# Graph attention: one edge per node and source tile by one-hot matmuls, the rest by gathers

## The edit

The 24 full source tiles of 128 nodes get one slot each per node. Beside the pair scatter, `take_lanes` reads up to 64 edges of each node, takes for each source tile the last edge that comes from it, and turns these choices into one-hot matrices (PICK) that go to DRAM; the edges that are left over are packed into a new list (AIDX), and new block and half counts are made from the longest list of each tile. `attend` then works on three blocks of 8 picked slots per tile, whose rows TensorE fetches by one-hot matmuls from the table in SBUF, held as three bf16 parts, and after them on blocks of gathered rows from the shorter lists. The own row, too, is added from three bf16 parts; the weighted rows are made from the sums in PSUM, and the own right row is subtracted at the end. One gather instead of two brings a tile's own rows. `A` is written to DRAM in the first convolution and read back ahead of the second.

```diff
+    g["A_in"] = s.sem("A_in")
+    g["KEPT"] = s.dram("KEPT", [T, P, NP], BF16)
     return g
 
 
...
+            pool.wait_ge(starts_ready, 1)
+            for t in range(T):
+                at = bass.IndirectOffsetOnAxis(ap=start_i[:, t:t + 1], axis=0)
+                pool.indirect_dma_start(runs[:, t, :], None, g["src"].unsqueeze(1), at).then_inc(long_in, 16)
...
+                    sp.dma_start(g["AIDX"][:, bass.ds(u * S, S)],
+                                 gidx[:, t, :, 1:GB]).then_inc(slots_out, 16)
...
+
+            def take_lanes(t):
+
+                ln = Steps(dve, lane_steps, t * LANE_STEPS + 3)
+                run = runs[:, bass.ds(t, 1), :].squeeze(1)
+                ln.mark(dve.tensor_copy(srcf[:, :], run))
+                ln.mark(dve.tensor_scalar(hi_i[:, :], run, int(math.log2(P)), None, ALU.logical_shift_right))
...
+                                                  op0=ALU.mult, op1=ALU.add))
+                ln.after(dve.scalar_tensor_tensor(out=key[:, :], in0=place_row[:, :], scalar=degc[:, 0:1],
+                                                  in1=key[:, :], op0=ALU.is_le, op1=ALU.mult))
+                ln.after(dve.tensor_tensor(same[:, :, :], free_bcast(hi_f[:, :], LS, 0),
+                                           free_bcast(tile_row[:, :], 0, LW), ALU.is_equal))
+                ln.after(dve.tensor_tensor(masked[:, :, :], same[:, :, :], free_bcast(key[:, :], LS, 0), ALU.mult))
+                ln.after(dve.tensor_reduce(best[:, :], masked[:, :, :], AX.X, ALU.max))
+                ln.after(dve.tensor_scalar(some[:, :], best[:, :], 0.5, None, ALU.max))
+                ln.after(dve.tensor_tensor(same[:, :, :], masked[:, :, :], free_bcast(some[:, :], 0, LW), ALU.is_equal))
+                ln.after(dve.tensor_reduce(taken[:, :], same[:, :, :].rearrange("p s k -> p k s"), AX.X, ALU.max))
+                ln.after(dve.scalar_tensor_tensor(out=left_f[:, :], in0=taken[:, :], scalar=0.0, in1=key[:, :],
+                                                  op0=ALU.is_equal, op1=ALU.mult))
+                ln.after(dve.tensor_scalar(over[:, :], left_f[:, :], 0.0, 0.0, ALU.is_gt, ALU.add,
+                                           accum_out=left_count[:, :]))
+                ln.after(dve.tensor_copy(left_counts[:, bass.ds(t, 1)], left_count[:, :]))
+                for r in range(LW // 8):
+                    top = packed[:, 8 * r:8 * r + 8]
...
+                    wait_count(dve, lane_steps, ln.base + ln.n, g["v_turns"])
+                    ln.mark(dve.max(out=top, in_=left_f[:, :]))
+                    if r < LW // 8 - 1:
+                        wait_count(dve, lane_steps, ln.base + ln.n, g["v_turns"])
+                        ln.mark(dve.match_replace(out=left_f[:, :], in_to_replace=top, in_values=left_f[:, :],
+                                                  imm_value=0.0))
...
+                wait_count(dve, lists_out, t * 32 + 1, g["v_turns"])
+                ln.after(dve.tensor_scalar(listed[:, :], packed_i[:, :], int(math.log2(LW)), None,
+                                           ALU.logical_shift_right))
+                dve.sem_inc(lists_ready, 1)
...
+                wait_count(dve, picks_turned, t * NB + NB, g["v_turns"])
+                for i in range(LS):
+                    ln.mark(dve.tensor_scalar(lane_pick[:, i, :], g["iota_b"][:, :], code[:, i:i + 1], None,
+                                              ALU.is_equal))
+                ln.wait()
+                dve.sem_inc(lane_picks_ready, 1)
...
+            def count_left():
+
+                en = Steps(dve, end_steps)
+                dve.wait_ge(lane_steps, T * LANE_STEPS + 3)
+                dve.sem_inc(lacks_ready, 1)
+                dve.sem_inc(left_ready, 1)
+                dve.wait_ge(left_turned, 1)
+                en.after(dve.tensor_reduce(most_left[:, :], bank(g, 5)[0:T, 0:P], AX.X, ALU.max))
...
                 assert st.n == T_STEPS
-                dve.sem_inc(g["v_turns"], 1)
+                take_lanes(t)
                 with dve.Fori(0, rounds) as r:
                     st = Steps(dve, sup_steps, (base + r) * U_STEPS)
                     st.mark(dve.memset(acc[:, 0, :], -BIG))
...
                 rounds, base = sizes(pe, t)
...
                     mm.then_inc(counts_ready, 1)
+            pe.wait_ge(left_ready, 1)
+            pe.transpose(bank(g, 5)[0:T, 0:P], left_counts[:, :], g["ident"][:, :]).then_inc(left_turned, 1)
+            pe.wait_ge(left_ready, 2)
...
+            def store_lanes(t, base):
+
+                for b in range(NB):
+                    wait_count(act, picks_turned, t * NB + NB + b + 1, g["act_turns"])
+                    if b == 0:
+                        wait_count(act, picks_out, t * 16 + 1, g["act_turns"])
+                    act.copy(pick[:, b * A1B * P:(b + 1) * A1B * P], turned_picks(b)[:, :]).then_inc(picks_copied, 1)
+                wait_count(act, picks_copied, t * NB + 2 * NB, g["act_turns"])
+                act.dma_start(g["PICK"][bass.ds(t, 1)].squeeze(0), pick[:, :]).then_inc(picks_out, 16)
+                wait_count(act, lists_ready, t + 1, g["act_turns"])
+                second = act.value_load(g["info"][0:1, 9, bass.ds(t, 1)], min_val=1, max_val=U + T - 1)
+                act.dma_start(g["AIDX"][:, bass.ds(base * S, S)], listed[:, 0:S]).then_inc(lists_out, 16)
+                act.dma_start(g["AIDX"][:, bass.ds(second * S, S)], listed[:, S:LW]).then_inc(lists_out, 16)
...
                 rounds, base = sizes(act, t)
+                store_lanes(t, base)
                 with act.Fori(0, rounds) as r:
                     with act.Fori(0, rounds) as q:
...
+            if own_degree:
+                sp.wait_ge(diag_ready, T)
+                for t in range(T):
+                    sp.dma_start(g["KEPT"][t], A[:, t, :]).then_inc(kept, 16)
...
@@ -1202,12 +1404,18 @@
...
+        if restore:
+            @block.sync
+            def _(sp):
+                for t in range(T):
...
+                st.after(dve.tensor_copy(pieces[1], some))
+                st.after(dve.tensor_tensor(pieces[2], some, pieces[1], ALU.subtract))
             groups(dve, body)
 
 
...
             own_rows(0)
             with pool.Fori(0, T) as t:
-                blocks, before = sizes_of(pool, g, t)
-                halves = halves_of(pool, g, t)
+                blocks, before = list_sizes(pool, g, t)
+                halves = list_halves(pool, g, t)
+                wait_count(pool, nid_in, t * 16 + 32, g["pool_turns"])
+                wait_count(pool, tile_done, t + 1, g["pool_turns"])
+                wait_count(pool, own_in, t * 16 + 16, g["pool_turns"])
+                with pool.If((t & 2) < 1):
+                    with pool.If((t & 1) < 1):
+                        own_rows(1)
...
+            def z_bank(n, i, w):
+
+                return g["banks"][:, bass.ds((n & 1) * nb + i, 1), 0:w * wd].squeeze(1)
+
+            def start_with_own(out, t, w):
+
+                for i in range(3):
+                    row = own_thirds[:, bass.ds(t & 1, 1), i, :].to_broadcast([P, w, wd])
+                    pe.matmul(out, g["ident_b"][:, :], row, start=(i == 0), stop=False, skip_group_check=True)
+
+            def add_picked(t, n, b):
+
+                if b == 0:
+                    wait_count(pe, own_split, t + 1, g["pe_turns"])
+                    wait_count(pe, pick_in, t * 16 + 16, g["pe_turns"])
+                wait_count(pe, z_free, n + 1, g["pe_turns"])
+                for i, (k, w) in enumerate(groups):
+                    out = z_bank(n, i, w)
+                    start_with_own(out, t, w)
+                    for c in range(w):
+                        at = b * B + k + c
+                        for third in range(3):
+                            mm = pe.matmul(out[:, c * wd:(c + 1) * wd],
+                                           pick[:, bass.ds(t & 1, 1), at * P:(at + 1) * P].squeeze(1),
+                                           thirds[:, at, third, :], start=False, stop=(c == w - 1 and third == 2),
+                                           skip_group_check=True)
+                    mm.then_inc(z_ready, 1)
...
+            def add_listed(t, n, m, both_halves):
...
                 wait_count(pe, z_free, n + 1, g["pe_turns"])
                 for i, (k, w) in enumerate(groups):
-                    out = g["banks"][:, bass.ds((n & 1) * nb + i, 1), 0:w * wd].squeeze(1)
-                    pe.matmul(out, g["ident"][:, :], G[:, bass.ds(n & (RING - 1), 1), k:k + w, :]
-                              .rearrange("p a k w -> p (a k w)"), start=True, stop=False)
-                    row = own[:, bass.ds(t & 1, 1), 1, :].to_broadcast([P, w, wd])
-                    pe.matmul(out, g["ident"][:, :], row, start=False, stop=True).then_inc(z_ready, 1)
+                    out = z_bank(n, i, w)
+                    start_with_own(out, t, w)
+                    pe.matmul(out, g["ident"][:, :], G[:, bass.ds(m & (RING - 1), 1), k:k + w, :]
```

(154 more changed lines are left out.)

257 lines of the change are left out of this document (189 added, 68 removed).

## The computation

```python
def _gatv2_conv(x, src, dst, Wl, bl, Wr, br, att, bias, Hh, Cc):
    s, d = _add_self_loops(src, dst)
    xl = (x @ Wl + bl).reshape(N, Hh, Cc)
    xr = (x @ Wr + br).reshape(N, Hh, Cc)
    e = jax.nn.leaky_relu(xl[s] + xr[d], NEG_SLOPE)
    logits = jnp.einsum('ehc,hc->eh', e, att)
    m = jax.ops.segment_max(logits, d, num_segments=N)
    a = jnp.exp(logits - m[d])
    denom = jax.ops.segment_sum(a, d, num_segments=N)
    a = a / (denom[d] + 1e-16)
    out = jax.ops.segment_sum(xl[s] * a[:, :, None], d, num_segments=N)
    return out.reshape(N, Hh * Cc) + bias
...
h = jnp.maximum(_layernorm(x, axis=-1), 0.0)
x = x + _L0_gnn_ref(h, edge_index, ...)   # SSG conv, then the two attentions
h = jnp.maximum(_layernorm(x, axis=-1), 0.0)
x = x + _L1_gnn_ref(h, edge_index, ...)   # three GCN convs with the same edge counts
h = jnp.maximum(_layernorm(x, axis=-1), 0.0)
x = x + _L2_gnn_ref(h, edge_index, edge_weight)
h = jnp.maximum(_layernorm(x, axis=-1), 0.0)
x = x + _L3_gnn_ref(h, edge_index, edge_attr_64, ...)
```

## Baseline

| | before |
|---|---|
| median of 3 runs | 6670.43 us (6659.77 to 6672.2) |
| profiled execution, its own time | 6675.32 us |
| its span in the trace | 6673.5 us |
| PE busy | 2351.8 us (35%) |
| DVE busy | 2695.2 us (40%) |
| ACT busy | 830.4 us (12%) |
| POOL busy | 3914.7 us (59%) |
| mean granted TensorE clock | 0.64 of full speed |

### One profiled run, no edit

How to read it: one execution, slowest core, us unless ns; L and a number is a source line. 1 busy time by engine, 2 the same in 40 slices (tenths; PEclk the granted TensorE clock), 3 DMA queues, 4 the chain that set the end, 5 groups by cost and what they waited for, 6 DMA issues and landing times. The chain is left out here.

```text
span 6673.5 us, 90860 instructions
## 1 busy us (share of the span) xinstructions
PE 2351.8 (35%) x14196; PEld 1728.1 (26%) x14197; DVE 2695.2 (40%) x6584; ACT 830.4 (12%) x1068; POOL 3914.7 (59%) x4064
## 2 busy tenths in 40 slices
PE   2001222100015777766744555655477600000001
PEld 1001222100013444444433444544364200000000
DVE  8334556321343555656632333333254412222221
ACT  0201222100750111111110000000002300000000
POOL 0457777777002777777745777777600067777774
PEclk9555555555556888888866667556688855555555
DMA  9210000000851323222222221211105722222221
GB/s 402 102 28 6 6 6 6 4 3 2 287 205 46 58 60 60 59 60 60 59 42 27 26 26 26 25 27 26 23 3 203 294 45 52 54 54 52 48 52 35
DMA packets 450458, 443.84 MB, mean 67 GB/s; under 512 B 331550, under 2 KB 358560, under 8 KB 450400
## 3 DMA queue, kind: packets, MB, share of 16 engines
q0 software_dynamic: 147264, 174.19, 14.0%
q1 hardware_dynamic: 279136, 183.55, 9.3%
q10 hardware_dynamic: 24000, 85.41, 3.2%
HBM read 345.79 MB, written 97.03 MB: 66 GB/s over the span
## 5 line engine op out<-in xcount | busy, mean ns | idle before, releaser
L1435 POOL DMA_INDIRECT gathered<-TAB,gat_idx x1752 | 1712.8, 978 | 614.4 <-issue 584.2
L708 POOL DMA_INDIRECT PAIR<-pair,pair_at x876 | 919.6, 1050 | 303.6 <-issue 303.6
L1915 POOL DMA_INDIRECT e_rows<-FEATURES,e_idx x876 | 840.7, 960 | 274.8 <-issue 265.9
L1511 PE MATMUL banks<-gathered,ident 128*128 (+1 forms) x1160 | 638.7, 644 | 893.4 <-issue 535.7
L1519 PEld LDWEIGHTS banks<-wgt,ident 128*128 128x128 f32 x3712 | 558.8, 218 | 178.1 <-issue 155.0
L1519 PE MATMUL banks<-wgt,ident 128*128 128x156 f32 (+1 forms) x3712 | 562.7, 312 | 113.2 <-DVEq L1603 112.4
L1514 PE MATMUL banks<-own,ident 128*128 (+1 forms) x1160 | 590.6, 601 | 0.0
L1511 PEld LDWEIGHTS banks<-gathered,ident 128*128 128x128 f32 x1160 | 280.6, 263 | 1080.8 <-issue 1059.1
L1577 DVE SCALAR_TENSOR_TENSOR H<-banks,arow 128x432 f32<-128x432 f32 (+2 forms) x580 | 268.2, 499 | 520.1 <-PE banks L1514 452.9
L2094 PE MATMUL banks<-ident,oxt 128*64 128x128 f32 x25 | 6.8, 417 | 1325.6 <-ACT oxt L2082 1325.6
L652 PE MATMUL banks<-differs,ident_b 128*128 128x32 bf16 (+6 forms) x3642 | 191.8, 221 | 752.8 <-DVEq L597 752.8
(11 more groups left out here) (328 smaller groups left out, 3934.9 us busy)
## 6 DMA issues: line engine op xcount, KB each, us to landing
PAIR<-fill ACTq DMA_DIRECT2D x25, 3200.0 KB, 34.2
rows<-PAIR SPq DMA_DIRECT2D x100, 800.0 KB, 6.4
prow<-PAIR SPq DMA_DIRECT2D x25, 3200.0 KB
gathered<-TAB,gat_idx POOLq DMA_INDIRECT x1752
PAIR<-pair,pair_at POOLq DMA_INDIRECT x876
e_rows<-FEATURES,e_idx POOLq DMA_INDIRECT x876
gat_idx<-GIDX SPq DMA_DIRECT2D x644, 1.0 KB
e_idx<-GIDX SPq DMA_DIRECT2D x322, 1.0 KB, 1.7
```

The source lines that it names most:

```text
L708: pool.indirect_dma_start(g["PAIR"], at, pair[:, k, c, :], None, bounds_check=OFF - 1, oob_is_err=False).then_inc(rest_out if j else first ...
L1435: pool.indirect_dma_start(G[:, k, c, :], None, left, at).then_inc(g_in[q], 16)
L1511: pe.matmul(out, g["ident"][:, :], G[:, bass.ds(n & (RING - 1), 1), k:k + w, :] .rearrange("p a k w -> p (a k w)"), start=True, stop=False)
L1915: pool.indirect_dma_start(G[:, k, c, :], None, table, at).then_inc(g_in[q], 16)
```

## Forecast, written ahead of the run

GpSimd's gathers were taken to bound both attentions. With fewer gathers, -290 us in the second attention and +113 us given back sum to about -175 us: 6495 us predicted, range 6360 to 6680.

## Measured

Run time went up by 1.6%.

The changed kernel takes 6778.03 us, median of 4 runs (6771.99 to 6783.0); the ratio to the kernel before (median 6669.07 us of 4 runs by then) is 1.0164, 95% interval 1.0151 to 1.0177. The profiled execution took 6771.99 us, its span is 6770.0 us, 96.5 us more than before.

A forecast was written before the change was run, and what follows sets the result against it.

The forecast's parts named there:

- The step that failed: Scatter stage: GpSimd's scatters hide nearly all of VectorE's 450 us of lanes; 30 us allowed for two-round tiles and the end.
- The lane work: VectorE, scatter stage: about 18 us a tile, five passes of 1536 elements at 1.18 ns and small ones, 450 us in all.
- The counts of work: Each attention: 520 gathers instead of 876; blocks rise from 116 to 75 picked and about 72 listed.
- No gain in the first attention: First attention: VectorE needs about 8 us a block and 4 us a tile, 1280 us, so nothing is gained.
- The second attention: Second attention: TensorE sums and refills in turn, about 6 us a block, 950 us, 290 us less.
- Smaller terms: Given back: slots-stage gathers 33 us, tables split in thirds 25, storing and reloading counts 15, start-up 10.
- The way to the other side that I named: Attentions in series, first +190 us, second -140; scatter stage +100: about 6900 us; chance of slower by over 0.2% 0.19.

## Review

### Why the prediction was wrong

I forecast 6495 us; the kernel took 6778. One step carried most of the error, 249 of some 270 us by the trace (279 us in the scatter stage where 30 were allowed); the first attention added 54.

- **The step that failed: VectorE is busy for 524 of 1230 us in the scatter stage, so 450 us more of it would hide nearly all behind GpSimd's scatters, at a price of 30 us.** The stage grew by 279 us, while the whole kernel grew by 96.5. The main cause: the lane work (choosing the edges, packing the list, making the one-hot rows) runs in series with the pair work of its tile on VectorE, and the sum of both is longer than GpSimd's time for the tile's scatters. With VectorE's lane work done for one tile only, and the transposes, copies and stores left in, the kernel took 6522.5 us, 2.0% less than the kernel before, and its scatters took 1194.5 us from first to last, against 1199 before the change and 1447 with it.
- **Idle was read as free.** Of the 706 us in which VectorE was idle there, only 415 us was a wait for GpSimd; the rest were gaps within its own chain, waits for exponentials, for results just written, for loop steps. A tile's edges are worked through in runs of 32, so 13 tiles have two rounds of pair work and 12 have one. The wait was 11.0 us in the mean in the tiles with two rounds, and 22.7 in those with one. The lane work takes 25.8, and the first exponential of a tile comes 3.2 us later: 29 us. In the tiles with two rounds 18 of the 29 us did not fit, 13 x 18 = 234 us. In those with one round 29 us replaced a wait of 28.5 at the most, and the step from tile to tile stayed at 42.9 us where the longest had been 42.7. The stretch of the tiles with two rounds went from 722 to 954 us, the rest up to the last scatter from 500 to 544: most of the loss lies in the tiles with two rounds, for which, with the end of the stage, the forecast had allowed 30 us. A tile with two rounds now takes 73.4 us, one with one round 42.9, from one start of VectorE's lane work to the next: 13 x 73.4 + 12 x 42.9 = 1469 us, which is about the stretch from the first lane work at 505 us to ScalarE's last logarithm at 1970.
- **The lane work was also mis-sized:** 18 us a tile forecast, 25.8 measured. The reduction over the outer index took 2.72 us, not 1.8, and the eight rounds of finding and striking out the eight largest took 5.8 us, since each waits for the one before. Even 18 us would not have been hidden: with the 3.2 us on ScalarE, 13 x (21.2 - 11.0), some 130 us by my estimate from these rows, would still have been lost in the tiles with two rounds.
- **Order on ScalarE** is a smaller part: with its copies and stores behind the tile's pair work the kernel took 6721.4 us, 57 us less than with them ahead of it, and still more than the kernel before.
- **The counts of work were right:** 520 gathers and 146 blocks per attention, as forecast (520 and 147), and GpSimd ceased to be the limit.
- **No gain in the first attention: right, with 54 us lost where none was forecast.** The forecast was that VectorE would need 8 us a block and 4 us a tile, as long as the stage took before. VectorE's chain does set the pace. A sum over channels made 0.60 us shorter took 89 us off the stage, 146 x 0.60 = 88, while 169 us less of TensorE's busy time, with one of three bf16 parts left, took nothing off it. The forecast's 8 us a block was near (7.3 to 7.9 us between the first steps of blocks within a tile in the timeline). What was too small was the 4 us a tile. In a tile with six blocks they follow each other after 7.3, 7.8, 7.8, 9.8, 7.9 and 14.4 us, together some 9 us more than six of the short steps: 2 us for splitting the next own row, and at the end VectorE waits for TensorE's last sum, so that its next block starts some 7.5 us behind the last one's multiply.
- **The second attention gained 292 us, as forecast (290), but not shown for the reason given.** The forecast had TensorE set its pace, summing and refilling in turn. With a third of the bf16 work it took 19 us more, but at a mean granted clock of 0.60 instead of 0.72, so that TensorE's busy time fell by only 36 us. With VectorE's sum over channels shorter by 39 us in all it took 28 us less, so VectorE's chain sets at least a part of the pace. The number came out right; which engine bounds the stage stays open.
- **Smaller terms:** up to the scatter stage 43 us (forecast 33 for the slots and 10 for the start; 25 more gathers take 31.2 us in the timeline), the first convolution and tables 12 (forecast 25 for the tables), the reloading of the counts nothing that shows (forecast 15).
- **The way to the other side that I named** was TensorE and VectorE in series in the attentions, with 100 us in the scatter stage. The first did not come in the first attention; the second did, almost three times as large. For the second attention it named 7 us a block and -140 us; with the forecast's own 4 us a tile, 147 blocks of 7 us would give -111.

The Trainium skill, Perfetto Trace Analysis, section "Identifying the Most-Contended Engine", finds the bottleneck by the highest occupancy. Here that names the right engine only narrowly: in the scatter stage after the change VectorE is busy for 1063 and GpSimd for 991 of 1515 us, 70% and 65%. The Trainium skill, Perfetto Trace Analysis, section "Optimization Strategy", looks in the gaps of the engine for what ends them; that is what tells the two apart in these traces, by the 415 us of waiting for GpSimd before and none after.

### What to carry to other kernels

Before work is put "beside" a stage that another engine bounds, read from the chain of waits how long the engine really waits for the bounding one, tile by tile: that wait, not the idle share, is the room (415 us here, not 706), and a mean over tiles can hide where it is short (11.0 us in the tiles with two rounds, 22.7 in the others, against 29 us of new work). Work that is placed ahead of an engine's share in a pipeline stands in series with it, and once the sum was longer here than the bounding engine's time for a tile, the rest was paid in full. A gather that is saved pays only down to the next engine's time per block: here the same exchange of gathers for blocks gained 292 us where VectorE's block is short and lost 54 us where it is long.

### What the runs showed of the hardware

- In these rows scatters of GpSimd get longer while VectorE runs an operation on two tensors in SBUF, not while it runs a reduction. Timeline of the kernel after, start and length in us (a length of 0.98 is the undisturbed one):

```profile
947.03 1.76 DVE L646 TENSOR_TENSOR same<-hi_f,tile_row 128x1536 f32<-128x1536 f32 x1
947.84 1.81 POOL L902 DMA_INDIRECT PAIR<-pair,pair_at  x1 [0.30 <-issue]
948.82 1.76 DVE L648 TENSOR_TENSOR masked<-same,lane_key 128x1536 f32<-128x1536 f32 x1
949.95 1.49 POOL L902 DMA_INDIRECT PAIR<-pair,pair_at  x1 [0.30 <-issue]
950.62 1.75 DVE L649 TENSOR_REDUCE best<-masked 128x24 f32<-128x1536 f32 x1
951.74 0.98 POOL L902 DMA_INDIRECT PAIR<-pair,pair_at  x1 [0.30 <-issue]
...
954.56 2.72 DVE L652 TENSOR_REDUCE taken<-same 128x64 f32<-128x1536 f32 x1
955.68 0.98 POOL L902 DMA_INDIRECT PAIR<-pair,pair_at  x1 [0.30 <-issue]
```

Both lengthened scatters end 0.86 us behind the end of the operation they met (949.65 behind 948.79, 951.44 behind 950.58). The mean scatter took 1129 ns with the lane work and 1044 without it for 24 tiles, 74 us in all over 876; as VectorE never waited for a scatter in the changed kernel, that is no term of the loss that can be added to it. The Trainium skill, GPSIMD Engine Reference, section "Specifications", says that GpSimd's interfaces to SBUF are shared with VectorE and contend with its instructions with two SBUF inputs; these rows agree.

- As many elements, 1536 f32, took 1753 ns to reduce along the inner index (to 24 results) and 2719 ns along the outer one (to 64).
- Less work on TensorE came with more time, in one run: with two thirds of the bf16 matmuls gone from the attentions, the f32 sums that were left took 378 ns in the mean where they had taken 351 in the first, and 373 for 324 in the second, at the lower granted clock (0.80 for 0.88, and 0.60 for 0.72); the stages took 12 and 19 us longer from first gather to first gather.
